# A pipelined decoder layer: the by-head copy of the self-attention keys moves from VectorE to GpSimd

**Profiler page.** How to read it: one execution, slowest core, us unless ns; L and a number is a source line. 1 busy time by engine, 2 the same in 40 slices (tenths; PEclk the granted TensorE clock), 3 DMA queues, 4 the chain that set the end, 5 groups by cost and what they waited for, 6 DMA issues and landing times.

```text
span 831.7 us, 21096 instructions
## 1 busy us (share of the span) xinstructions
PE 715.3 (86%) x5954; PEld 587.8 (71%) x5954; DVE 666.6 (80%) x2519; ACT 603.3 (73%) x2610; POOL 210.8 (25%) x296
## 2 busy tenths in 40 slices
PE   0367888989898998989898999989898999988677
PEld 0346676868677786868787777878687777767456
DVE  7757788897978888897979788897979788776643
ACT  2465878696969788796969778786969788783632
POOL 7001112314131232314131232314131232214032
PEclk9778999999999999999999999999999999989598
DMA  7514332231423332231423333231413333201100
GB/s 190 163 35 137 87 103 78 78 110 39 113 73 89 101 88 79 84 103 40 112 63 89 101 88 91 81 95 47 112 56 89 101 88 90 72 19 46 45 13 13
DMA packets 79337, 68.68 MB, mean 83 GB/s; under 512 B 12984, under 2 KB 79296, under 8 KB 79296
## 3 DMA queue, kind: packets, MB, share of 16 engines
q1 hardware_dynamic: 79296, 68.20, 29.4%
HBM read 13.38 MB, written 4.19 MB: 21 GB/s over the span
## 4 chain that ended last, share of the span: by engine, by line
PE 58%; DVE 19%; ACT 12%; issue 7%; POOL 2%; SPq 1%; DMA 1%; DVEq 0%; POOLq 0%; ACTq 0%
PE bank L1324 21%; ACT space L589 10%; PE bank L1198 9%; PE bank L1271 6%; PE bank L1186 5%; PE bank L1287 4%; PE bank L1176 4%; PE bank L1227 3%; PE bank L1259 3%; DVE bank L880 2%; DVE nmax L827 2%; DVE h L821 1%; PE small L1245 1%; DVE q_split L803 1%; DVE space L889 1%
## 5 line engine op out<-in xcount | busy, mean ns | idle before, releaser
L589 ACT ACTIVATE space<-bank,nmax 128x128 f32<-128x128 f32 x1024 | 367.6, 416 | 41.9 <-DVE nmax L880 23.8
L589 ACT ACTIVATION_READ_ACCUMULATOR space<-bank,nmax 128x1 f32 x1024 | 258.7, 255 | 0.0
L1324 PE MATMUL bank<-w_experts,turned_h 128*128 128x512 f32 x768 | 199.0, 403 | 0.0
L1324 PEld LDWEIGHTS bank<-w_experts,turned_h 128*128 128x128 f32 x768 | 140.2, 191 | 27.8
L880 DVE CUSTOM_DVE_ANT_0 bank<-bank,mask 128x128 f32<-128x128 f32 x512 | 131.8, 324 | 13.3 <-PE bank L1259 12.2
L661 ACT ACTIVATE space<-bank,r_c 128x256 f32<-128x256 f32 x128 | 55.1, 472 | 85.8 <-PE bank L1324 71.4
L515 POOL TENSOR_TENSOR space<-space 128x256 f32<-128x256 f32 x128 | 95.0, 742 | 75.9 <-ACT space L661 61.4
L1271 PE MATMUL bank<-ident,space 128*128 128x128 f32 x512 | 86.9, 302 | 14.6 <-ACT space L589 14.6
L827 DVE TENSOR_REDUCE nmax<-bank 128x4 f32<-128x512 f32 x128 | 85.5, 679 | 10.9 <-PE bank L1227 10.9
L536 POOL TENSOR_TENSOR o<-v,w_tok 128x512 f32<-128x512 f32 x16 | 17.0, 1060 | 288.6 <-DMA w_tok<-w_row 288.6
L1271 PEld LDWEIGHTS bank<-ident,space 128*128 128x128 f32 x512 | 60.7, 151 | 32.0 <-ACT space L589 21.9
(11 more groups left out here) (116 smaller groups left out, 1214.2 us busy)
## 6 DMA issues: line engine op xcount, KB each, us to landing
qs<-q_split SPq DMA_DIRECT2D x192, 128.0 KB, 2.4
ks_in<-k_split SPq DMA_DIRECT2D x96, 128.0 KB, 2.4
ks<-k_split SPq DMA_DIRECT2D x96, 128.0 KB, 2.4
x_in<-in_x SPq DMA_DIRECT2D x16, 256.0 KB, 2.7
c_in<-in_ctx SPq DMA_DIRECT2D x16, 256.0 KB, 3.0
out<-space SPq DMA_DIRECT2D x16, 256.0 KB, 2.2
space<-in_L_ffn_expert_weights SPq DMA_DIRECT2D x3, 512.0 KB, 7.2
w_tok<-w_row SPq DMA_DIRECT2D x64, 4.0 KB
```

What stands on the lines that cost most here:

```text
L589: last = nc.scalar.activation(e[:, u % SLOTS, hh, b, :], scores[:, col:col + P], ACT.Exp, bias=nmax[:, u, hh * PAIR + b:hh * PAIR + b + 1] ...
L1324: last = nc.tensor.matmul(bank[:, bank_of(f"f{f}"), :], turned_h3[:, xp, c, b * TOK:(b + 1) * TOK], WE[:, wp, c, col:col + 2 * D], start=( ...
```

**Starting point.**

- time, median of 3 runs: 834.68 us (833.36 to 835.04)
- the profiled execution: 833.52 us, span 831.7 us
- TensorE matmul (PE): 715.3 us busy, 86%
- VectorE (DVE): 666.6 us, 80%
- ScalarE (ACT): 603.3 us, 73%
- GpSimd (POOL): 210.8 us, 25%
- chain of waits, by engine: PE 58%, DVE 19%, ACT 12%, issue 7%, POOL 2%
- mean granted TensorE clock: 0.948 of full speed

**Computes.**

```python
x = x + self_attention(layernorm(x))        # A = softmax(scores, axis=2): per key, over the queries' axis
x = x + cross_attention(layernorm(x), ctx)  # |i - j| <= 64, else -inf
x = x + experts(layernorm(x))               # 8 experts, the two best of the router's softmax

def self_attention(X):
    Q = X @ Wq + bq; K = X @ Wk + bk; V = X @ Wv + bv
    Q, K, V = (t.reshape(N, heads, L, dh) for t in (Q, K, V))   # a plain reshape, no transpose
    scores = jnp.einsum('neax,nebx->neab', Q * scale, K)
    A = jax.nn.softmax(scores, axis=2)
    Out = jnp.einsum('neab,neax->neax', A, V)
    return Out.reshape(N, L, H) @ Wo + bo
```

**Change tried.**

`lay_k1` leaves the end of VectorE's list, where it stood between `split_later` (which works in the first iteration only) and `invert_r`. It is put into GpSimd's list behind `residual1` (L499, the sum of x and the first bias) and ahead of `deviation2` (L486, the deviation of x1). Operands, waits and the semaphore that it raises are the same; the waits are made as instructions of their own.

```diff
--- GpSimd, iteration
+                def lay_k1():
+
+                    if active(i, PROJECT):
+                        wait_alone(pool, laid["k1"], MOVES * 16 * (gp + 1))
+                        wait_alone(pool, self_scored, UNITS * gp)
+                        nc.gpsimd.tensor_copy(ks1[:].rearrange("r e (g t) -> r e g t", t=8),
+                                              ks1_in[:].rearrange("r g (e t) -> r e g t", t=8)).then_inc(k1_laid, 1)
...
                 residual2()
                 residual1()
+                lay_k1()
                 clear_v2()
                 deviation2()
--- VectorE, iteration
-                def lay_k1():
-
-                    if active(i, PROJECT):
-                        dve.wait_ge(laid["k1"], MOVES * 16 * (gp + 1))
-                        wait(dve, self_scored, UNITS * gp)
-                        nc.vector.tensor_copy(ks1[:].rearrange("r e (g t) -> r e g t", t=8),
-                                              ks1_in[:].rearrange("r g (e t) -> r e g t", t=8)).then_inc(k1_laid, 1)
...
                 split_later()
-                lay_k1()
                 invert_r()
```

**Outcome.** Change in run time: +2.4%.

The changed kernel takes 854.57 us (median of 4 runs, 853.97 to 855.17) against 834.23 us before: ratio 1.0244, 95% interval 1.0226 to 1.0262. Its profiled execution has a span of 852.2 us (831.7 before), 20.5 us more. VectorE is busy 651.6 us instead of 666.6, GpSimd 239.5 instead of 210.8.

The account below looks back on a forecast made before the run. TensorE was taken to bound the steady stages (86% busy), the chain of waits running mostly through it. 12 full stages x 1.45 to 2.4 us gave 17 to 29, taken as 22, over 834.5: 856 us, range 843 to 876.

Parts of the forecast that it names:

- Taking the copy from VectorE buys next to nothing: End of VectorE's list: removing its 1.22 us copy in 16 stages gains almost nothing, since VectorE then waits longer for TensorE's transpose.
- The copy delays the deviation of x1, in a loop that isn't made up: GpSimd's copy between sum and deviation adds to VectorE's wait before normalizing x1; the loop through the next stage keeps the loss.
- The copy takes 3.1 us, bounds 1.9 and 4.5: Estimated length of GpSimd's 128x2048 copy, from its 1.81 us fill of 2048 elements and 1.29 us two-input add of 512.
- VectorE's wait and TensorE's slack absorb 1.65 us together: VectorE's 0.66 us before the first score maximum plus 1.0 us before TensorE needs the context's bank; beyond, TensorE stalls about 1.45.
- up to 2.4 us: Upper loss per stage: statistics of the next x come later, and with them GpSimd's second sums.
- 12 full iterations carry the loss: The loss was counted over 12 full stages at 1.45 to 2.4 us each, 17 to 29 us, taken as 22.

**Why the prediction met the size, and which of its steps failed.**

856 us was predicted (843 to 876) and 854.57 measured. The main cause is the place of the copy in GpSimd's list. It stands between a sum that can't start before x1 has its statistics and the deviation of x1 that VectorE waits for next. That wait grew from 1.40 to 3.26 us, and a full iteration from 46.57 to 47.78 us. With the same copy on GpSimd put ahead of that sum the kernel took 832.58 us, ratio 0.9986 [0.9974, 0.9998] to the kernel before; with VectorE's copy kept and GpSimd made to repeat it between that sum and the deviation it took 855.94 us. So GpSimd as the engine costs nothing where its copy meets an idle stretch, the freed VectorE gives nothing, and the delay of the deviation is enough for the loss.

- *Taking the copy from VectorE buys next to nothing.* Right. The freed 1.1 us turned into a wait of 1.03 us, one work earlier than predicted: ahead of the reciprocal, for ScalarE, and not ahead of the copy of the last turned block. A full iteration is equally long with the copy on VectorE and without it (47.79 and 47.78 us) once GpSimd's delay is there.
- *The copy delays the deviation of x1, in a loop that isn't made up.* Right: 1.86 us at the normalization of x1, and 1.21 us in each of the 12 full iterations (46.57 to 47.78 us). TensorE's lower granted clock, which the prediction didn't have, makes an estimated 1.7 of these 14.5 us.
- *The copy takes 3.1 us, bounds 1.9 and 4.5.* Oversized. It takes 1.90 us, the lower bound, close to GpSimd's fill (1.81 us for 2048 elements) and far from the sums with two inputs. Half of it took 1.04 us, so by these two sizes about 0.84 ns an element of a partition over 0.18 us.
- *VectorE's wait and TensorE's slack absorb 1.65 us together.* This step failed as the main term. TensorE's wait for the PSUM bank of the context, which the expert products take over, did behave so: 1.9 - 1.65 gives 0.25 us and 0.38 were measured. But it was the lesser path. GpSimd's sums for the second sequence's experts start when the next x has its statistics, and the third normalization, that of x2, waited 0.22 us already before the change for the deviation that comes behind them: no slack at all. Only VectorE's 0.66 us absorb anything: 1.86 - 0.66 = 1.2 us, against 1.11 measured at that normalization. With GpSimd repeating only half of the copy, a delay of 1.04 us, TensorE didn't wait for the bank (its group of products took 2.28 us, as before), and an iteration still lost about a quarter of a microsecond. With GpSimd's deviation of x2 put ahead of the last of these sums the changed kernel took 847.96 us, 6.6 us less (a full iteration 0.60 us shorter, 0.44 at an equal clock), while the same edit gave the kernel before nothing (834.40 us). The prediction had named this path, but only as its upper end, "up to 2.4 us", with the oversized copy.
- *12 full iterations carry the loss.* Incomplete: in the profiled executions 5.4 of the 20.5 us are lost ahead of the first full one, which the sum left out. The granted clock fell there too, from 0.95 and 0.96 to 0.91 and 0.88 in the two iterations that lost most; how the 5.4 us divide between the delay and the clock stays open.

So the total came out well because errors cancelled: a copy taken 1.2 us too long, and the start and the binding path taken too light. With the measured copy of 1.9 us the same sum gives 12 x 0.25 to 12 x 1.24, or 3 to 15 us, and not the 20.3 us measured. That 856 lies so close to 854.57 is luck; the way and the cause are not.

**What to carry to other kernels.**

An operation that moves to an idle engine costs by what stands behind it in that engine's list, not by the engine's busy share: look for the work that a busier engine waits for next, and put the newcomer ahead of a wait of its host that is there anyway, if its own operands have come by then. Here that wait was 8.6 us; the copy first waited 2.68 us in it for its keys, took 1.9 and left 4.02. When adding up slack, follow each chain from the delayed work to where it returns. The chain with the least slack counts, and where the engine at its end already waited for it, here 0.22 us, it has none. Behind the critical work can be nearly as bad as ahead of it (849.61 against 854.57 us) where the two engines hinder each other.

**What the runs showed of the hardware that was not expected.**

- A float32 normalization of VectorE from SBUF to SBUF that starts beside a running copy of GpSimd takes 1964 ns instead of about 410 and ends 0.14 us after the copy. This was seen with the copy placed directly behind the deviation, where the kernel took 849.61 us; the stretched normalization, 2.29 us instead of 0.73, is the one delay found there. Beside a second sum of 0.73 us the pair of normalizations took 1.14 us instead of 0.74. VectorE's copy of a turned block, which reads PSUM, kept its 0.69 us beside the same copy. The Trainium skill, page "VectorE: DVE Perf Modes", section "The perf-mode tier table", lists a float32 tensor_scalar in SBUF at 2x. In its part "Why PSUM operands drop a tier" it holds a float32 work with an operand in PSUM to 1x. The Trainium skill, page "GPSIMD Engine Reference", section "Key points", has GpSimd share its SBUF interfaces with VectorE. The three observations fit this. No run here changed the mode itself, so that it is the mode that decides is not shown.
- TensorE's granted clock fell to half, 1.2 of 2.4 GHz, for about 3 us in an iteration of the changed kernel. Every full iteration there has a mean clock of 0.96, but only half of those of the kernel before. The window ahead of the fall and the one behind it, changed kernel (length, busy us of PE, PEld, DVE, ACT, POOL, then the granted clock, the DMA share and GB/s):

```profile
466.00:469.00 3.00, 1.78 (x23) 1.31 (x24) 3.00 (x22) 2.25 (x13) 0.00 (x0) 0.98 0.00 0
469.00:472.00 3.00, 3.00 (x15) 2.94 (x15) 3.00 (x23) 3.00 (x17) 0.00 (x0) 0.50 0.06 6
```

  Ahead of the fall TensorE is busy 1.78 of 3 us; the kernel before has the same 1.78 of 3 us there in an iteration in which the clock stays at 1.00. In the kernel before, iterations at 0.96 take 46.71 us in the mean and those at 1.00 take 46.43. Six more at 0.28 us make an estimate of 1.7 of the 20.5 us; what tips the clock there stays open.
